# Rotated queries in a twelve-stage kernel: output products moved to the ends of the stage, key sides of two heads in row tiles, another order of TensorE's work

**Profiler page.** One profiled execution on the slowest core, in us unless ns is written; L12 is line 12 of the kernel. 1 busy time (PEld: TensorE's weight loads), 2 busy tenths in 40 slices (PEclk: granted clock), 3 DMA queues, 4 the chain that ended last, 5 costly groups with the idle time before them and its releaser, 6 DMA issues. The chain is left out here.

```text
span 1215.5 us, 16923 instructions
## 1 busy us (share of the span) xinstructions
PE 1047.7 (86%) x6162; PEld 663.0 (55%) x6162; DVE 665.0 (55%) x1365; ACT 439.9 (36%) x1047; POOL 192.2 (16%) x217
## 2 busy tenths in 40 slices
PE   7999998889978998889889998846889899976667
PEld 6845665567724667654435665334444366644546
DVE  4437664733234223336756664567676566647775
ACT  1127562422232221222226663133232565623251
POOL 1100000400011000004450000110245200052100
PEclk9999999989988898989998999766799899988969
DMA  6460000200054000201240000400115000000000
GB/s 168 125 212 1 2 1 18 79 1 1 1 187 139 1 1 1 86 1 50 59 111 1 1 1 1 127 1 1 32 57 193 12 1 2 2 5 0 1 1 17
DMA packets 56123, 51.56 MB, mean 42 GB/s; under 512 B 20907, under 2 KB 52459, under 8 KB 55787
## 3 DMA queue, kind: packets, MB, share of 16 engines
q1 hardware_dynamic: 56043, 50.49, 13.7%
HBM read 49.96 MB, written 0.52 MB: 42 GB/s over the span
## 5 line engine op out<-in xcount | busy, mean ns | idle before, releaser
L799 DVE TENSOR_REDUCE small<-bank 128x1 f32<-128x512 f32 x192 | 119.4, 682 | 42.6 <-PE bank L691 42.6
L691 PE MATMUL bank<-ctx_keys,q_area 64*128 64x512 f32 x384 | 101.3, 646 | 5.9 <-ACT work L830 3.3
L724 PE MATMUL bank<-q_area,ctx_rows 128*64 128x256 f32 x768 | 93.5, 386 | 1.8 <-ACT q_area L818 1.8
L322 POOL TENSOR_TENSOR small<-small 128x1 f32<-128x1 f32 x48 | 26.9, 560 | 424.5 <-DVE small L313 424.5
L791 DVE COPY q_area<-bank 128x512 f32<-128x512 f32 x96 | 65.8, 686 | 28.1 <-PE bank L701 28.1
L830 ACT ACTIVATE work<-bank,small 128x512 f32<-128x512 f32 x96 | 65.5, 692 | 34.9 <-DVE small L799 34.9
L830 ACT ACTIVATE head_w<-bank,small 128x512 f32<-128x512 f32 x96 | 65.5, 693 | 32.7 <-DVE small L799 32.7
L818 ACT COPY q_area<-bank 128x512 f32<-128x512 f32 x96 | 56.1, 584 | 53.0 <-PE bank L701 52.6
L613 DVE TENSOR_TENSOR q_area<-bank,rope_q 96x512 f32<-96x512 f32 x64 | 43.6, 682 | 49.9 <-PE bank L551 49.9
L724 PEld LDWEIGHTS bank<-q_area,ctx_rows 128*64 128x64 f32 x768 | 51.5, 137 | 31.7 <-issue 9.0
L551 PE MATMUL bank<-work,head_w 128*96 128x512 f32 x128 | 61.9, 607 | 0.0
(11 more groups left out here) (317 smaller groups left out, 2005.4 us busy)
## 6 DMA issues: line engine op xcount, KB each, us to landing
head_w<-in_L_Wqc SPq DMA_DIRECT2D x32, 224.0 KB, 2.5
out_w<-in_L_Wo SPq DMA_DIRECT2D x3, 2048.0 KB, 9.2
layer_w<-in_L0f_Wgu SPq DMA_DIRECT2D x2, 1760.0 KB, 11.5
head_w<-in_L_Wr SPq DMA_DIRECT2D x48, 64.0 KB, 2.4
layer_w<-in_L3f_W SPq DMA_DIRECT2D x3, 1024.0 KB, 9.6
layer_w<-in_L2f_W SPq DMA_DIRECT2D x3, 704.0 KB
head_w<-in_L_Wq SPq DMA_DIRECT2D x16, 128.0 KB, 2.1
ctx_rows<-in_ctx SPq DMA_DIRECT2D x4, 512.0 KB, 4.6
```

The source lines that it names most:

```text
L691: mm = pe.matmul(c.bank[2 * (p % 2) + odd][:, :], q_all[lo:lo + DC, b, 4 * m:4 * m + 4].rearrange("p j s -> p (j s)"), c.ctx_keys[lo:lo + ...
L724: mm = pe.matmul(c.bank[6][DC * odd:DC * odd + DC, 0:2 * P], rows[:, b, k], probs_t[b % 2][:, k, odd].rearrange("p m n -> p (m n)"), start ...
L799: dve.tensor_reduce(neg_max[:, 4 * i + u:4 * i + u + 1], c.bank[u][:, :], AX.X, ALU.max, negate=True).then_inc(maxed, 1)
```

**Old kernel.**

| what | value |
|---|---|
| time, median of three runs | 1225.02 us (1221.61 to 1228.68) |
| time of the profiled execution | 1217.25 us |
| its span | 1215.5 us |
| TensorE busy | 1047.7 us (86%) |
| VectorE busy | 665.0 us (55%) |
| ScalarE busy | 439.9 us (36%) |
| GpSimd busy | 192.2 us (16%) |
| the stage in layer 2, from 544.7 to 638.6 us, within 540 to 640 us: PE, DVE, POOL busy | 86.7, 64.3, 42.4 of 100 us |

**Reference program.**

```python
q_hk = (hidden_q @ Wq.T).reshape(Bv, Sv, H, K)
q_big = jnp.einsum('bshk,hkq->bshq', q_hk, w_kc_q)
q_big = _apply_rope(q_big, sin_q[None, :, None, :], cos_q[None, :, None, :])
kv_r = _apply_rope(kv_c, sin_k[None], cos_k[None])
q_r = jnp.einsum('bshq,hqr->bhsr', q_big, W_qr)
k_r = jnp.einsum('bld,hdr->bhlr', kv_r, W_kr)
scores = jnp.einsum('bhsr,bhlr->bhsl', q_r, k_r)
attn = jax.nn.softmax(scores, axis=-1)
ctx_c = jnp.einsum('bhsl,bld->bhsd', attn, kv_r)
ctx_lat = jnp.einsum('bhsd,hkd->bhsk', ctx_c, w_kc_kv)
return ctx_lat.transpose(0, 2, 1, 3).reshape(Bv, Sv, H * K) @ Wo.T
```

**Patch.** The output products leave the loop: eight heads' are made before the stage's first key side, in two banks, four heads to a bank and a copy, and eight after the last expansion. The weights of the odd heads' key sides are loaded into partitions 64 to 127, and the key sides of two heads are made in turns, in two row tiles and two banks. The order in the loop becomes: key sides of a pair, latent, expansion of the head before, absorbed queries of an earlier pair, latent, expansion. GpSimd's subtraction waits for two of VectorE's four products of a head, not for all. Six key sides are kept where there were four.

```diff
-    return wq, wc, c.head_w[0:DC, at + 512:at + 704], c.head_w[0:DC, at + 704:at + 768]
+    lo = DC * (h % 2)
+    return wq, wc, c.head_w[lo:lo + DC, at + 512:at + 704], c.head_w[lo:lo + DC, at + 704:at + 768]
...
                 sp.wait_ge(big_made, h - 3)
+                sp.wait_ge(g_made, (h - 4) // 2 + 1)
                 load_head(c, sp, layer, h)
...
+            def output_products(quarter):
+                for half in range(2):
+                    for odd in range(2):
+                        h = 4 * quarter + 2 * half + odd
+                        mm = pe.matmul(u_bank(quarter)[DC * odd:DC * odd + DC, half * D:half * D + D], wv[:, h], wo[:, h], start=True, stop=True)
+                mm.then_inc(u_made, 1)
+
+            def key_sides(pr):
+                for odd in range(2):
+                    wait_head(c, pe, layer, 2 * pr + odd)
+                if pr:
+                    pe.wait_ge(g_copied, 2 * pr)
+                if pr >= 3:
+                    pe.wait_ge(q_copied, pr - 2)
+                for s in range(2):
+                    for odd in range(2):
+                        _, _, wr, wk = head_slot(c, layer, 2 * pr + odd)
+                        mm = pe.matmul(c.bank[7 * odd][0:HQ, s * DC:(s + 1) * DC], wr[:, s * HQ:(s + 1) * HQ], wk, start=True, stop=True)
+                mm.then_inc(g_made, 1)
...
+            def absorb(pr):
+                pe.wait_ge(rotated, 4 * (pr + 1))
+                pe.wait_ge(g_copied, min(2 * pr + 6, H))
+                if pr:
+                    pe.wait_ge(q_copied, pr)
...
+            c.arrived(pe, f"L{layer}_out")
+            for quarter in range(2):
+                output_products(quarter)
             norm.turned(pe)
...
+            for j in range(pairs + 2):
+                if j < pairs:
+                    key_sides(j)
+                    latent(2 * j)
+                if 1 <= j <= pairs:
+                    expand(2 * j - 1)
+                if j == pairs:
+                    pe.wait_ge(big_read, 4 * (H - 1))
+                    for quarter in range(2, 4):
+                        output_products(quarter)
+                if j >= 2:
+                    absorb(j - 2)
+                if j < pairs:
+                    latent(2 * j + 1)
+                    expand(2 * j)
...
             for h in range(H):
+                pool.wait_ge(big_read, 4 * h + 2)
+                pool.tensor_tensor(rot[h % 4][:, 0], rot[h % 4][:, 0], part[h % 2][0], ALU.subtract).then_inc(rotated, 1)
                 pool.wait_ge(big_read, 4 * (h + 1))
-                pool.tensor_tensor(rot[h % 4][:, 0], rot[h % 4][:, 0], part[h % 2][0], ALU.subtract).then_inc(rotated, 1)
                 pool.tensor_tensor(rot[h % 4][:, 1], rot[h % 4][:, 1], part[h % 2][1], ALU.add).then_inc(rotated, 1)
...
+            def copy_output_products(quarter):
+                act.wait_ge(u_made, quarter + 1)
+                act.copy(u_all[:, 2 * quarter:2 * quarter + 2].rearrange("p a d -> p (a d)"), u_bank(quarter)[:, :]).then_inc(u_copied, 1)
```

More of the change, by code:

```diff
@@ L396, in load_head @@
         pairs = ((cut(c.head_w, at, D + DCQ), d[n + "_Wqc"][h]),)
-    c.load(sp, f"{n}_head{h % 4}", *pairs, (c.head_w[0:DC, at + 512:at + 768], d[n + "_Wr"][h]))
+    lo = DC * (h % 2)
+    c.load(sp, f"{n}_head{h % 4}", *pairs, (c.head_w[lo:lo + DC, at + 512:at + 768], d[n + "_Wr"][h]))
 def wait_head(c, engine, layer, h):
@@ L493, in queries_rotated @@
     part = [[cut(c.work, 1024 + 1024 * i + TOK * j, TOK)[0:HQ] for j in range(2)] for i in range(2)]
-    g_sb = [cut(c.work, 3072 + 128 * i, 2, DC)[0:HQ] for i in range(4)]
+    g_sb = [cut(c.work, 3072 + 128 * i, 2, DC)[0:HQ] for i in range(6)]
+    u_all = cut(c.work, 5120, 8, D)
+    wo, wv = cut(c.out_w, 0, H, D), cut(c.out_w, 4096, H, DC)
     cos = [c.rope_q[:, s * SEQ:(s + 1) * SEQ].unsqueeze(1).to_broadcast([HQ, BATCH, SEQ]) for s in (0, 1)]
     sin = [c.rope_q[:, s * SEQ:(s + 1) * SEQ].unsqueeze(1).to_broadcast([HQ, BATCH, SEQ]) for s in (2, 3)]
-    u_product, u_copy, u_copied = output_products(c, layer)
-    g_made, g_copied, qh_made, qh_copied, big_made, big_read, rotated, q_made, q_copied = (
+    g_made, g_copied, qh_made, qh_copied, big_made, big_read, rotated, q_made, q_copied, u_made, u_copied = (
         c.stage_sem(f"L{layer}_{n}") for n in ("g_made", "g_copied", "qh_made", "qh_copied", "big_made", "big_read",
-                                         "rotated", "q_made", "q_copied"))
+                                         "rotated", "q_made", "q_copied", "u_made", "u_copied"))
     x_masked, x_highed, x_lowed, w_masked, w_highed, w_lowed = (
@@ L505, in queries_rotated, with u_bank @@
     masked = c.xn.rearrange("p t d -> p (t d)")
+    pairs = H // 2
     def big(h):
         return [c.bank[3 + 2 * (h % 2) + s] for s in range(2)]
+    def u_bank(quarter):
+        return c.bank[3 + quarter % 2]
     with nc.Block() as block:
@@ L519, in _ @@
         def _(pe):
-            norm.turned(pe)
[L521 to L566, removed]
@@ new lines, in latent @@
+            def latent(h):
+                if h >= 2:
+                    pe.wait_ge(qh_copied, h - 1)
+                if h == 0:
+                    pe.wait_ge(x_highed, KD)
+                    pe.wait_ge(x_lowed, KD)
+                pe.wait_ge(w_highed, h + 1)
+                pe.wait_ge(w_lowed, h + 1)
+                terms = [(w[h % 2][:, k], x[:, k]) for w, x in ((w_high, x_high), (w_high, x_low), (w_low, x_high)) for k in range(KD)]
+                for j, (w, x) in enumerate(terms):
+                    mm = pe.matmul(c.bank[1 + h % 2][:, :], w, x, start=j == 0, stop=j == len(terms) - 1)
+                mm.then_inc(qh_made, 1)
@@ new lines, in expand @@
+            def expand(h):
+                wc = head_slot(c, layer, h)[1]
+                pe.wait_ge(qh_copied, h + 1)
+                if h == 0:
+                    pe.wait_ge(u_copied, 2)
+                if h >= 2:
+                    pe.wait_ge(big_read, 4 * (h - 1))
+                for s in range(2):
+                    mm = pe.matmul(big(h)[s][0:HQ, :], wc[:, s * HQ:(s + 1) * HQ], qh_sb[h % 2], start=True, stop=True)
+                mm.then_inc(big_made, 1)
+            def absorb(pr):
[3 more added lines that the diff above has]
+                    pe.wait_ge(q_copied, pr)
+                for s in range(2):
+                    for odd in range(2):
+                        h = 2 * pr + odd
+                        mm = pe.matmul(c.bank[7][DC * odd:DC * odd + DC, :], g_sb[h % 6][:, s], rot[h % 4][:, s],
+                                       start=s == 0, stop=s == 1)
+                mm.then_inc(q_made, 1)
@@ L625, in high_weights, with copy_key_side @@
                 act.copy(w_high[h % 2].rearrange("p k n -> p (k n)"), masked[:, D * (h % 2):D * (h % 2 + 1)]).then_inc(w_highed, 1)
+            def copy_output_products(quarter):
+                act.wait_ge(u_made, quarter + 1)
+                act.copy(u_all[:, 2 * quarter:2 * quarter + 2].rearrange("p a d -> p (a d)"), u_bank(quarter)[:, :]).then_inc(u_copied, 1)
+            def copy_key_side(h):
+                act.wait_ge(g_made, h // 2 + 1)
+                if h >= 6:
+                    act.wait_ge(q_made, h // 2 - 2)
+                act.copy(g_sb[h % 6], c.bank[7 * (h % 2)][0:HQ, 0:2 * DC].rearrange("p (s d) -> p s d", s=2)).then_inc(g_copied, 1)
@@ L627, in _, with copy_latent, copy_queries @@
+            def copy_latent(h):
+                act.wait_ge(qh_made, h + 1)
+                if h >= 2:
+                    act.wait_ge(big_made, h - 1)
+                act.copy(qh_sb[h % 2], c.bank[1 + h % 2][:, :]).then_inc(qh_copied, 1)
+            def copy_queries(pr):
+                act.wait_ge(q_made, pr + 1)
+                act.copy(q_all[:, :, pr], c.bank[7][:, :].rearrange("p (b s) -> p b s", b=BATCH)).then_inc(q_copied, 1)
             high_weights(0)
             high_weights(1)
[L629 to L646, removed]
@@ new lines, in _ @@
+            for quarter in range(2):
+                copy_output_products(quarter)
+            for j in range(pairs + 2):
+                if j < pairs:
+                    copy_key_side(2 * j)
+                    copy_key_side(2 * j + 1)
+                    copy_latent(2 * j)
+                    if 2 * j + 2 < H:
+                        high_weights(2 * j + 2)
+                if j == pairs:
+                    for quarter in range(2, 4):
+                        copy_output_products(quarter)
+                if j >= 2:
+                    copy_queries(j - 2)
+                if j < pairs:
+                    copy_latent(2 * j + 1)
+                    if 2 * j + 3 < H:
+                        high_weights(2 * j + 3)
```

**Forecast.** TensorE was to stay the limit at 9.0 to 9.5 us a pair, VectorE close behind. 13 us for eight pairs plus 1 us for both ends, 14 us a stage, 28 us for two layers: 1225 - 28 = 1197 us, range 1187 to 1211.

**After the run.** Faster: a run takes 3.0% less time than it did.

| | before | after |
|---|---|---|
| median | 1223.76 us (4 runs, 1221.61 to 1228.68) | 1187.92 us (4 runs, 1184.79 to 1190.74) |
| ratio, with its 95% interval | | 0.9696 (0.9667 to 0.9724): 37 us less; the medians differ by 35.8 us |
| span of the profiled execution | 1215.5 us | 1183.0 us |
| TensorE / VectorE busy in it | 86% / 55% | 87% / 56% |

The account below looks back on a forecast made before the run.

Parts of the forecast that it names:

- some 2.1 us can go from a pair: Loop on TensorE: output product 0.65, wait for its copy 0.56, idle 0.46, key side some 0.45; 2.1 us at most.
- only 1.65 us of it can be cashed: Loop: VectorE needs 8.25, up to 8.9 us a pair, TensorE 9.0 to 9.5; 1.65 us a pair, 13 us for eight.
- The collision that the forecast feared: Loop: GpSimd's addition may collide with VectorE's split of the weights (1.4 us a head); VectorE allowed up to 8.9 us a pair.
- One microsecond for both ends of a stage: Stage start and end: moved output products fall mostly into TensorE's idle time; plus 1 us gained for both ends together.
- a little more: Stage end: matmuls behind the wait for GpSimd ran slow (2.56 us against 1.94 in the loop); filled gaps may return some.
- GpSimd's shorter wait helps at the end: Stage end: TensorE's 3.26 us wait for GpSimd shortens by about one operation.
- The way to the other side: Loop: waits stretch VectorE to 11.6 us a pair, exposed products add some 2 us a stage; near 1236 us; slower 0.03.

**Why the prediction was right in kind and a quarter too small.**

The forecast was 28 us less, 1197 us, within 1187 to 1211. Measured were 37 us by the ratio; the median, 1187.92 us, lies at the fast end of that range, and two of the four runs lie below it.

**The main cause.** TensorE paced the loop over pairs of heads before and paces it after, and its sequence for a pair went from 11.13 to 8.97 us. The runs split that up. With the output products alone moved out of the loop, the pair took 9.98 us: 1.15 us for the products and the wait for their copy. With six buffers for key sides instead of four and nothing else, it took 10.62 us: 0.51 us for a wait behind the absorbed queries. With the row tiles alone undone in the kernel after (the key sides of two heads in the same rows of TensorE's array again, not in two halves of it), it took 9.29 us: 0.33 us for the key sides. Together 1.99 of 2.16 us; the remaining 0.17 us were not tried alone. Five pairs in the middle of the stage went from 55.69 to 45.33 us, with TensorE busy in 44.91 of them.

**That TensorE sets the pace, and that some 2.1 us can go from a pair: right.** The forecast added up 0.65 + 0.56 + 0.46 + 0.45 = 2.1 us from the timeline (output product, wait for its copy, wait behind the absorbed queries, one key side); 2.16 went. The key side was put too high, 0.45 where 0.33 was measured.

**That only 1.65 us of it can be cashed, because VectorE comes close to the limit: the first step that failed.** The forecast let VectorE need up to 8.9 us a pair and TensorE 9.0 to 9.5, and counted with 9.5. VectorE was busy for 41.96 of the 45.33 us, 8.4 us a pair, and waited for expansions for only 2.5 us in five pairs. It fits under TensorE's 8.97, barely. The collision that the forecast feared is there, but small: with GpSimd's earlier subtraction the masking of the weights took 0.39 instead of 0.28 us, and the split kept its 1.38. So nothing was to be taken off the sum on TensorE. In the five middle pairs 10.36 us were gained in layer 2 and 10.34 in layer 3 where 8.25 were forecast: 4.2 us missed in the two layers together.

The profile shows that the split of the weights takes 1.38 us on average in the loop and 0.42 at the start of the stage, where GpSimd stands still; the first split there in the kernel after:

```profile
545.25 0.42 DVE L635 TENSOR_TENSOR wq_parts<-head_w,xn 128x256 fp32r<-128x256 f32 x1
```

This is the contention that the Trainium skill tells of (SBUF — State Buffer, section "Who interferes with whom"): a VectorE instruction with two SBUF inputs contends with a GpSimd instruction that reads SBUF. The trace agrees: 0.42 us alone, 1.38 beside GpSimd's operations.

**One microsecond for both ends of a stage: the second step that failed, and the larger miss.** The first two pairs, with the start, were to give 3.3 us a stage; they gave 5.84 in layer 2 and 5.61 in layer 3. The last pair, the end and the start of the next stage were to give 1.65 + 1 = 2.65 us; they gave 2.14 + 1.32 = 3.46 in layer 2 and 3.54 in layer 3. That is 6.6 us missed in the two layers together. The forecast allowed "a little more" for the matmuls that run slow; the runs showed a change of TensorE's granted clock in its place, at the start with the order beside it.

At the end: before, TensorE idled 3.26 us for GpSimd, and the first scores behind ran at a mean clock of 0.50 of full speed in layer 2 (the lower of the two levels) and 0.64 in layer 3; after, with output products in that gap, they ran at 1.00, and the same work took 4.73 instead of 6.05 us. It is the products there, and not GpSimd's shorter wait beside them, that do it: with the products moved and GpSimd's waits as before, the first scores also ran at 1.00 and took 4.73 us.

At the start, from VectorE's first masking to the key side that opens the third pair:

| what the kernel does | layer 2 | granted clock | layer 3 | granted clock |
|---|---|---|---|---|
| before | 22.15 us | 0.77 | 22.04 us | 0.75 |
| before, with eight spare products at the start | 22.35 us | 0.77 | 19.42 us | 0.91 |
| before, with the products moved out of the loop to both ends | 20.03 us | 0.74 | 17.39 us | 0.88 |
| after, but without products at the start | 17.85 us | 0.81 | 17.37 us | 0.79 |
| after | 16.31 us | 0.90 | 16.43 us | 0.89 |

Taking the products and their waits out of the two pairs is worth 2.3 and 2.0 us (second row against third). Products at the start raised the clock in layer 3 in both kernels with the old order, in layer 2 in neither. What else the change does took another 3.7 and 1.0 us off (third row against last). The row tiles are 0.5 us of that (16.78 and 16.89 us without them); six buffers in the kernel before (22.07 and 21.97 us) and GpSimd's finer waits (16.22 and 16.32 us without them) give nothing that counts. By elimination most of the rest is the order (key sides made two at a time, two latent queries ahead of the first expansion); the order was not tried alone, and why the two layers differ stays open.

**That GpSimd's shorter wait helps at the end: right, and next to nothing.** With the coarser wait put back the pair kept its 8.96 us, the end of the stage grew by 0.6 us, not by one operation (1.27 us), and the kernel took 1183.77 us, ratio 0.9652 (0.9614 to 0.9689), no slower than with the finer waits (0.9696, 0.9667 to 0.9724). A chain through GpSimd was not what held the loop.

**The way to the other side**, a loop tied so closely to VectorE that a pair takes 11.6 us, did not come: TensorE waited for a split for 0.3 us in five pairs.

**What to carry to other kernels.**

When an engine's timeline is nearly gapless, its durations and gaps for one period are the sum to forecast; before that sum is cut for a second engine, divide that engine's busy time by the periods, and if it fits, let the sum stand. A short idle time that the profile puts down to "issue" can be a buffer further back: read which copy on another engine ended just before the idle time did, and what that copy waited for. The ends of a stage need a term of their own, read from the granted clock there: here they held more of what the forecast missed than the loop did. Work that waits for nothing, such as products of weights, can stand in the gap ahead of a stage change and keep TensorE's clock up for what follows (here 4.73 instead of 6.05 us); ahead of the start of a stage the same work did so in one layer and not in the other.

**What the runs showed of the hardware that was not expected.**

- Two key sides in two row tiles took 0.56 us for eight matmuls of 64 columns, and 0.89 us in the same rows: 0.33 us saved, not the 0.45 of a whole key side. The Trainium skill (TensorEngine Tiling (Array Packing), section "Theoretical Speedup") gives up to 2 for a dimension of at most 64; the trace gives 0.89 / 0.56 = 1.6.
- GpSimd's earlier start cost VectorE's masking about what GpSimd's addition gained: with the finer waits the masking took 0.39 us and GpSimd's addition 1.32 us; with the coarse ones 0.28 and 1.45. The split took 1.38 and 1.40 us.
- The same eight products at the start of the stage, in the kernel before, stood ahead of a granted clock of 0.91 in layer 3 and of 0.77 in layer 2, and the stretch took 19.42 and 22.35 us. With the products moved out of the loop it was 0.88 and 0.74 again, 17.39 and 20.03 us.
